# The second products of the last two experts in fp32, in an eight-core mixture-of-experts kernel

## The chip, the cores and the metric

The kernel runs on the 8 cores of one Trainium2 chip (two dies of four cores). Every core runs the same program on its own share of the data and no core talks to another. The metric is the device time of the slowest core in microseconds, as the median of several executions. The profile is one further execution, taken on the slowest core, here core 5.

## The reference

Two layers are computed on x of shape (2, 1024, 256) in fp32. Layer 0 is a gated recurrent layer (GRU with a condition vector) over 1024 steps, whose output h goes through a mixture of 14 experts. Layer 1 mixes the features by a normalised weight matrix and then runs a feed-forward net of 1024 inner features with ternary weights and activations rounded to integers. The part that the change touches is this:

```python
logits = x @ gate_w.T
probs = softmax(logits); top2_p, top2_i = top_k(probs, 2)
w = top2_p / maximum(top2_p.sum(-1), 1e-10)
hh = einsum('nd,edf->nef', x, w1) + b1          # first product: 256 -> 512, all 14 experts
hh = gelu(hh)
all_out = einsum('nef,efd->ned', hh, w2) + b2   # second product: 512 -> 256
moe_out = w[:, 0:1] * all_out[n, top2_i[:, 0]] + w[:, 1:2] * all_out[n, top2_i[:, 1]]
result = clip(x + moe_out, -100, 100)
```

## The kernel before, in words

Four cores share a batch row, and each has every fourth of its 1024 positions, so 256 tokens in two tiles of 128. The recurrent layer is solved by repeated sweeps over four blocks of 256 steps, in a loop that takes up the first half of the time. All 14 experts are then computed for all 256 tokens, and the gates (zero for the experts that were not chosen) weigh their outputs.

The expert stage is spread over four engines. SyncE loads each expert's weights (1 MB, w1 and w2 together) into one of eight slots: five in the tensor `main`, three in `head`. Expert 12 lies in the last slot of main, expert 13 in the first of head. Products of fp32 precision are made from fp16 halves: a value v is held as hi = fp16(v) and lo = fp16(v - hi), and a product is hi*hi + hi*lo + lo*hi, three fp16 products in place of one.

The weights' high parts are made by ScalarE (`high(e, which)`, line 731; `which` is 0 for w1 and 1 for w2), the low parts by VectorE (`low(e, which)`, line 1107). `LATER` (line 222) is the order in which the two do this; `done_at` turns it into semaphore counts.

TensorE runs, expert by expert, `up` (the first product, in two halves of 12 matmuls of 256 columns each, line 473) and `down` (the second product, 24 matmuls, line 486). The order written out at lines 521 to 539 is up(0), up(1), then down(e), up(e + 2) for each e. So the last are down(11), up(13), down(12), last_down.

ScalarE takes the first product from PSUM through the GELU into `hid` (fp32, line 741, four instructions of one 128-row piece each) and rounds each pair of pieces into `hid_hi` (line 746). VectorE then makes `hid_lo` (`hidden_low`, line 1103). There is one `hid`; `hid_hi` and `hid_lo` have two places each, for even and odd experts. So ScalarE waits, ahead of an expert's GELUs, for the low part of the expert before (`hid_made`) and for the second product of two experts before (`dn_made`).

VectorE's order in iteration e is: hidden_low(e + 1), low(e + 1, 1), low(e + 3, 0), accumulate(e) (line 1177: acc += gate * second product, once for each token tile), and from e = 5 on a piece of the preparation of layer 1's weights: `magnitudes` (line 1144), `weight_scales`, and from e = 8 nine steps of `ternary` (lines 1162, 1164, 1166), two for each expert and the last one with e = 12.

The last expert is different already. `last_down` (lines 490 to 501) has no fp16 parts: it takes `hid` and the loaded w2 as fp32 operands, 8 matmuls of 256 columns. Its gate is not divided by the scale of the fp16 weights. Behind it stand the clip to +-100 (line 1181), the residual sum (line 1183) and layer 1, whose first product is at line 545.

Of the kernel before, what the change touches and what calls it, by code (L numbers as in the profile page):

```python
# [5 lines left out]
P = 128  # L6
NB, T, D = 2, 1024, 256
KD = D // P
NE, FF = 14, 512
KF = FF // P  # L10
# [4 lines left out]
TOK = T // RES  # L15
# [34 lines left out]
ALU, ACT = mybir.AluOpType, mybir.ActivationFunctionType  # L50
# [7 lines left out]
def build(nc, a):  # L58
    ctx = ExitStack()
    with ctx:  # L60
        def sb(name, shape, dt=F32):
            return ctx.enter_context(nc.sbuf_tensor(name, shape, dt))

        cut = lambda buf, at, size: buf[:, at:at + size]
# [32 lines left out]
        b1_sb = sb("b1_sb", [P, NE, KF])  # L97
# [26 lines left out]
        room = sb("room", [P, 12324])  # L124
# [24 lines left out]
        own_states = lambda t: state32[:, 2 * t:2 * t + 2, :, RES:BL + 1:RES].rearrange("p b k t -> p k b t")  # L149
        hid = cut(room, 2064, KF * TOK).rearrange("p (f t) -> p f t", f=KF)  # L150
        hid_hi, hid_lo = (cut(room, 3088 + i * 1024, 1024).bitcast(F16).rearrange("p (b f t) -> p b f t", b=2, f=KF) for i in range(2))
        hT_hi, hT_lo = (sb(name, [P, KD, TOK], F16)[:] for name in ("hT_hi", "hT_lo"))
        of_half = lambda tile, t: tile[:, :, t * P:(t + 1) * P].rearrange("p k (b t) -> p k b t", b=2)
        hT_parts = lambda part, t: of_half((hT_hi, hT_lo)[part], t)
        acc, x1 = (cut(room, 5648 + i * 512, NT * D).rearrange("p (n d) -> p n d", n=NT) for i in range(2))
# [7 lines left out]
        lg, dl, ex, pr, pr2, eq, cd, sel1, sel, gate, gate_dn = (by_expert(i) for i in range(11))  # L163
# [20 lines left out]
        p_up = [banks[0:2], banks[2:4]]  # L184
# [3 lines left out]
        def p_dn(e, t):  # L188
            return banks[6][:, 0:D] if (e, t) == (NE - 1, 1) else banks[4 + e % 2][:, t * D:(t + 1) * D]
# [29 lines left out]

        LATER = [(2, 0), (3, 0)] + [p for e in range(2, NE - 1) for p in ((e, 1), (e + 2, 0)) if p[0] < NE]
        done_at = {p: i + 1 for i, p in enumerate(LATER)}

        block = ctx.enter_context(nc.Block())
# [67 lines left out]
        def _(pe):  # L293
            mm = nc.tensor.matmul
# [192 lines left out]
                                      start=(i + f == 0), stop=(i == 2 and f == KF - 1), skip_group_check=True)  # L487
                    last.then_inc(s["dn_made"], 1)

            def last_down():  # L490

                e = NE - 1
                w2 = w_raw(e, 1).rearrange("p (k c) -> p k c", k=KF)
                pe.wait_ge(ld_e[e], 16)
                pe.wait_ge(s["acc_made"], NT * (e - 1))
                pe.wait_ge(s["gelu_made"], KF * NE)
                for t in range(NT):
                    for f in range(KF):
                        last = mm(p_dn(e, t), hid[:, f, t * P:(t + 1) * P], w2[:, f], start=(f == 0), stop=(f == KF - 1),
                                  skip_group_check=True)  # L500
                    last.then_inc(s["dn_made"], 1)

# [20 lines left out]
            up(1, 0)  # L523
            up(1, 1)
            for e in range(NE):
                if e == NE - 1:
                    last_down()
                    break
                down(e)
                if e == 8:  # L530
                    weight_sums()
                if e == 1:
                    turn_gates()
                if e + 2 < NE:
                    up(e + 2, 0)
                if e == 1:
                    base()
                if e + 2 < NE:
                    up(e + 2, 1)

            pe.wait_ge(s["mix_chain"], KD)
            for k in range(KD):
                pe.wait_ge(s["x1_made"], k + 1)
                for t in range(NT):
                    last = mm(p_mix[t][:, 0:D], mix_y[:, k, t * P:(t + 1) * P], x1[:, k], start=(k == 0), stop=(k == KD - 1))
# [37 lines left out]
        def _(act):  # L583
            A = nc.scalar.activation
# [148 lines left out]
            def hidden(e):  # L733
                for half in range(2):
                    act.wait_ge(s["up_made"], 2 * e + half + 1)
                    if e:
                        act.wait_ge(s["hid_made"], e)
                    if e > 1:
                        act.wait_ge(s["dn_made"], NT * (e - 1))
                    for f in (2 * half, 2 * half + 1):  # L740
                        A(hid[:, f], p_up[e % 2][half][:, f % 2 * TOK:(f % 2 + 1) * TOK], ACT.Gelu, bias=b1_sb[:, e, f:f + 1],  # L741
                          scale=1.0 / PRE_SCALE).then_inc(s["gelu_made"], 1)
                    if e == NE - 1:
                        continue
                    act.wait_ge(s["gelu_made"], KF * e + 2 * half + 2)
                    A(hid_hi[:, e % 2, 2 * half:2 * half + 2], hid[:, 2 * half:2 * half + 2], ACT.Copy).then_inc(s["hid32_made"], 1)  # L746
# [14 lines left out]
            for e in range(2, NE):  # L761
                hidden(e)
                if e == 2:
                    act.wait_ge(s["gateT_made"], 1)
                    A(gateT, p_small[0:NE, P:P + TOK], ACT.Copy).then_inc(s["gateT_copied"], 1)
                if e < NE - 1:
                    high(e, 1)
                if e + 2 < NE:
                    high(e + 2, 0)
# [22 lines left out]
        def _(dve):  # L792
# [379 lines left out]
            def accumulate(e):  # L1172
                for t in range(NT):
                    dve.wait_ge(s["dn_made"], NT * e + (t + 1 if e == NE - 1 else NT))
                    if e:
                        dve.wait_ge(s["acc_made"], NT * (e - 1) + t + 1)
                    V.scalar_tensor_tensor(out=acc[:, t], in0=p_dn(e, t), scalar=(gate_dn if e < NE - 1 else gate)[:, t, e:e + 1], in1=acc[:, t],  # L1177
                                           op0=ALU.mult, op1=ALU.add).then_inc(s["acc_made"], 1)
                    if e == NE - 1:
                        dve.wait_ge(s["acc_made"], NT * e + t + 1)  # L1180
                        V.tensor_scalar(acc[:, t], acc[:, t], -100.0, 100.0, ALU.max, ALU.min).then_inc(s["clip_made"], 1)
                        dve.wait_ge(s["clip_made"], t + 1)
                        V.tensor_tensor(x1[:, t], x_res[:, t], acc[:, t], ALU.add).then_inc(s["x1_made"], 1)

            for e in range(1, NE):
                if e + 1 < NE - 1:
                    hidden_low(e + 1)
                    low(e + 1, 1)
                if e + 3 < NE:
                    low(e + 3, 0)  # L1190
                if e == 1:
                    dve.wait_ge(s["base_made"], 1)
                    V.tensor_copy(acc.rearrange("p n d -> p (n d)"), p_base[:, 0:NT * D]).then_inc(s["base_taken"], 1)  # L1193
                    dve.wait_ge(s["base_taken"], 1)
                    accumulate(0)
                accumulate(e)
                if e in (5, 6, 7):
                    if e == 5:
                        dve.wait_ge(s["ld_l1"], 16 * 3)
                    magnitudes(e - 5)  # L1200
                if e == 8:
                    weight_scales()
                if 8 <= e <= 12:
                    for n in range(2 * (e - 8), min(2 * (e - 7), 9)):
                        ternary(n)
# [122 lines left out]
```

## Time and profile before

| what | value |
|---|---|
| median of 3 runs | 243.14 us (243.11 to 243.47) |
| profiled execution | 243.21 us |
| its span on the slowest core (5) | 241.7 us |
| spans of the eight cores | 239.0 to 241.7 us |
| busy TensorE, VectorE, ScalarE | 77%, 81%, 67% of the span |
| expert loop on core 5, first `up` to the end of last_down | about 130 to 217 us |

The span is from the first to the last instruction of one core; the profiled execution's own time is 1.5 us longer. The expert loop is followed by some 24 us of layer 1, a chain in which mostly one engine works at a time. What an instruction is worth in the loop is to be read from which engine is waited for in the part of the loop in which it stands, and the end of the loop moves all that follows.

### The profile page before, as it was taken

The page shows a single profiled execution, that of the slowest core. Times are in us where ns is not written, and L with a number is a line of the kernel's source. Part 1 is how long each engine was busy: PE and PEld are TensorE (multiplying, and loading weights), DVE is VectorE, ACT ScalarE, POOL GpSimd, SP SyncE. Part 2 cuts the span into 40 slices and gives each one's busy share as a digit, 9 for nine tenths or more (in the row PEclk, how much of TensorE's full clock was granted, in tenths as well). Part 3 has the DMA queues.
Part 4 walks back from the last instruction along what each step waited for, and adds up shares of the span by engine and source line. Part 5 has one row for each costly group of instructions (what it writes and reads, how often), then busy time and mean ns, then how long its engine had stood idle before and what let it go on. Part 6 is the DMA issues. An engine that isn't in the chain of part 4 may idle for free.

```text
span 241.7 us, 4529 instructions; the slowest of 8 cores (239.0 to 241.7 us)
## 1 busy us (share of the span) xinstructions
PE 185.2 (77%) x1378; PEld 139.9 (58%) x1378; DVE 195.9 (81%) x360; ACT 161.7 (67%) x306; POOL 7.5 (3%) x21
## 2 busy tenths in 40 slices
PE   0265799998999967665429898999987878794834
PEld 0143466666888834432217686888876766682323
DVE  0477779999988999999974659778999999996482
ACT  2246878887788787766539877789987577401630
POOL 5000000000000000000003030000000000000000
PEclk9999999999999999999956999999999999999785
DMA  5999950000093000000002998446100000000001
GB/s 126 293 300 361 331 188 0 0 4 0 24 344 159 1 0 0 3 0 0 1 0 91 301 300 305 148 155 229 49 0 0 3 0 1 4 0 0 0 0 46
DMA packets 4515, 22.77 MB, mean 94 GB/s; under 512 B 894, under 2 KB 1292, under 8 KB 2316
## 3 DMA queue, kind: packets, MB, share of 16 engines
q1 hardware_dynamic: 4348, 22.47, 28.0%
q8 instruction: 12, 0.20, 0.4%
q14 instruction: 11, 0.09, 0.1%
q10 hardware_dynamic: 144, 0.01, 0.0%
HBM read 22.21 MB, written 0.26 MB: 93 GB/s over the span
## 4 chain that ended last, share of the span: by engine, by line
PE 39%; DVE 24%; issue 16%; ACT 15%; DMA 4%; DVEq 1%; ACTq 0%; SPq 0%; PEld 0%; PEldq 0%
PE bank L303 18%; PE bank L473 8%; PE bank L486 7%; DMA head<-in_first 4%; PE bank L298 3%; DVE w_split_sb L1107 3%; ACT room L741 3%; ACT w_split_sb L731 3%; ACT room L646 2%; DVE room L1177 2%; DVE room L957 2%; DVE room L1103 2%; DVE room L1032 2%; DVE room L963 1%; DVE room L1241 1%
## 5 line engine op out<-in xcount | busy, mean ns | idle before, releaser
L486 PE MATMUL bank<-w_split_sb,room 128*128 128x256 f16 x312 | 36.2, 272 | 7.2 <-DVE w_split_sb L1107 5.5
L646 ACT ACTIVATE room<-bank,vb_act 128x256 f32<-128x256 f32 x72 | 30.1, 474 | 14.7 <-PE bank L303 14.5
L303 PE MATMUL bank<-parts 128*128 128x256 f16 x192 | 28.9, 307 | 13.8 <-ACT parts L596 8.1
L486 PEld LDWEIGHTS bank<-w_split_sb,room 128*128 128x128 f16 x312 | 30.0, 98 | 12.4 <-issue 9.0
L473 PE MATMUL bank<-hT_hi,w_split_sb 128*128 128x256 f16 x224 | 35.0, 280 | 0.2 <-ACT room L746 0.2
L741 ACT ACTIVATE room<-bank,b_sb 128x256 f32<-128x256 f32 x56 | 23.1, 466 | 15.7 <-DVE room L1103 7.9
L303 PEld LDWEIGHTS bank<-parts 128*128 128x128 f16 x192 | 20.4, 109 | 18.9 <-issue 14.9
L303 PE MATMUL bank<-room,parts 128*128 128x256 f16 x144 | 21.5, 272 | 8.0 <-DVE room L1037 8.0
L298 PE MATMUL bank<-pre,ident_in 128*128 128x512 f16 x72 | 23.8, 385 | 4.4 <-DVE room L963 4.4
L473 PEld LDWEIGHTS bank<-hT_hi,w_split_sb 128*128 128x128 f16 x224 | 22.5, 101 | 3.6 <-issue 0.5
L303 PEld LDWEIGHTS bank<-room,parts 128*128 128x128 f16 x144 | 13.4, 97 | 17.8 <-issue 11.7
L303 PE MATMUL bank<-state,parts 128*128 128x256 f16 x160 | 23.6, 279 | 0.0
L1103 DVE TENSOR_TENSOR room<-room 128x1024 f16<-128x1024 f32 x13 | 15.9, 1221 | 8.0 <-ACT room L746 7.8
L473 PE MATMUL bank<-hT_lo,w_split_sb 128*128 128x256 f16 x112 | 22.1, 280 | 0.0
L876 DVE TENSOR_TENSOR_SCAN state<-keep,taken 128x515 f16<-128x515 f16 x16 | 19.6, 1227 | 0.2
L1107 DVE SCALAR_TENSOR_TENSOR w_split_sb<-main,w_split_sb 128x1024 f16<-128x1024 f32 x16 | 19.2, 1218 | 0.4 <-ACT w_split_sb L731 0.2
L303 PEld LDWEIGHTS bank<-state,parts 128*128 128x128 f16 x160 | 16.0, 100 | 5.1 <-issue 0.6
L746 ACT ACTIVATE room<-room 128x512 f16<-128x512 f32 x26 | 16.4, 630 | 2.4
L731 ACT ACTIVATE w_split_sb<-main 128x1024 f16<-128x1024 f32 x16 | 16.3, 1041 | 0.0
L957 DVE TENSOR_TENSOR_SCAN room<-room 128x515 f32<-128x515 f32 x12 | 14.7, 1226 | 0.7
L1177 DVE SCALAR_TENSOR_TENSOR room<-bank,room 128x256 f32<-128x256 f32 x28 | 12.3, 476 | 0.3 <-DVE room L1193 0.2
L473 PEld LDWEIGHTS bank<-hT_lo,w_split_sb 128*128 128x128 f16 x112 | 11.3, 101 | 1.6
(187 smaller groups left out, 285.9 us busy)
## 6 DMA issues: line engine op xcount, KB each, us to landing
main<-in_w SPq DMA_DIRECT2D x10, 1024.0 KB, 11.9
head<-in_w SPq DMA_DIRECT2D x4, 1024.0 KB, 9.0
head<-in_first SPq DMA_DIRECT2D x2, 768.0 KB, 9.8
head<-in_first SPq DMA_DIRECT2D x2, 512.0 KB, 8.6
pre<-in_wgT SPq DMA_DIRECT2D x1, 1024.0 KB, 14.6
pre<-in_wuT SPq DMA_DIRECT2D x1, 1024.0 KB, 15.1
pre<-in_wdT SPq DMA_DIRECT2D x1, 1024.0 KB, 18.6
head<-in_uw SPq DMA_DIRECT2D x1, 768.0 KB, 12.9
```

The costliest lines, as they stand in the source:

```text
L298: mm(sums(gt, n)[:], weights[:], pre[:, part, gt, n % NBL], start=(part == pieces[0]), stop=True, skip_group_check=True)
L303: last = mm(sum_m(gt, n, m), weights[:, gt, k, m * P:(m + 1) * P], values[:, k], start=(first and k + m == 0), stop=True, skip_group_check ...
L473: last = mm(p_up[e % 2][half][:, f % 2 * TOK:(f % 2 + 1) * TOK], w1_part(e, part)[:, k, f * P:(f + 1) * P], states[:, k], start=(i + k == ...
L486: last = mm(p_dn(e, t), values[:, e % 2, f, t * P:(t + 1) * P], w2_part(e, part)[:, f], start=(i + f == 0), stop=(i == 2 and f == KF - 1), ...
L646: last = A(values[:, n % of, m], sum_m(gt, n, m), ACT.Tanh, bias=vb_act[:, gt * KD + m:gt * KD + m + 1], scale=0.5 / SUM_SCALE)
L731: A(w_part(e, which, 0), w_raw(e, which), ACT.Copy, scale=W_SCALE).then_inc(s["hi_made"], 1)
L741: A(hid[:, f], p_up[e % 2][half][:, f % 2 * TOK:(f % 2 + 1) * TOK], ACT.Gelu, bias=b1_sb[:, e, f:f + 1], scale=1.0 / PRE_SCALE).then_inc(s ...
L876: V.tensor_tensor_scan(flat(state16[:, n % NBL])[:, 0:SPAN], flat(keep16[:, n % 3])[:, 0:SPAN], flat(taken16[:, n % 2])[:, 0:SPAN], 0.0, A ...
L957: V.tensor_tensor_scan(flat(state32[:, n % NBL])[:, 0:SPAN], flat(keep[:, n % 3])[:, 0:SPAN], flat(taken[:, n % 2])[:, 0:SPAN], 0.0, ALU.m ...
L1103: V.tensor_tensor(hid_lo[:, e % 2], hid, hid_hi[:, e % 2], ALU.subtract).then_inc(s["hid_made"], 1)
L1107: V.scalar_tensor_tensor(out=w_part(e, which, 1), in0=w_raw(e, which), scalar=W_SCALE, in1=w_part(e, which, 0), op0=ALU.mult, op1=ALU.subt ...
L1177: V.scalar_tensor_tensor(out=acc[:, t], in0=p_dn(e, t), scalar=(gate_dn if e < NE - 1 else gate)[:, t, e:e + 1], in1=acc[:, t], op0=ALU.mu ...
```

## The change

The second product of expert 12 is done as that of expert 13 was: 8 fp32 matmuls, with no high and low parts of its weights and of its activations. `last_down` becomes `down_whole(e)` for e = 12 and 13. ScalarE's `high(12, 1)` and its two roundings into hid_hi for expert 12 go, VectorE's `hidden_low(12)` and `low(12, 1)` go, and `LATER` is one entry shorter. The activations of expert 13 no longer go into `hid` but into a second fp32 place, `hid_whole[1]`, which lies over both places of `hid_hi`; expert 11 is the last that needs these. ScalarE's wait for `hid_made` ahead of expert 13's GELUs is for 12 (the low part of expert 11) in place of 13, and its wait for the second product of expert 11 is as it was. Gates of expert 12 are taken undivided.

```diff
+        FIRST_WHOLE = NE - 2
+        hid_whole = (hid, cut(room, 3088, 1024).rearrange("p (f t) -> p f t", f=KF))
...
-        LATER = [(2, 0), (3, 0)] + [p for e in range(2, NE - 1) for p in ((e, 1), (e + 2, 0)) if p[0] < NE]
+        LATER = [(2, 0), (3, 0)] + [p for e in range(2, NE - 2) for p in ((e, 1), (e + 2, 0))]
...
-            def last_down():
-
-                e = NE - 1
+            def down_whole(e):
+
                 w2 = w_raw(e, 1).rearrange("p (k c) -> p k c", k=KF)
                 pe.wait_ge(ld_e[e], 16)
                 pe.wait_ge(s["acc_made"], NT * (e - 1))
-                pe.wait_ge(s["gelu_made"], KF * NE)
+                pe.wait_ge(s["gelu_made"], KF * (e + 1))
                 for t in range(NT):
                     for f in range(KF):
-                        last = mm(p_dn(e, t), hid[:, f, t * P:(t + 1) * P], w2[:, f], start=(f == 0), stop=(f == KF - 1),
+                        last = mm(p_dn(e, t), hid_whole[e - FIRST_WHOLE][:, f, t * P:(t + 1) * P], w2[:, f], start=(f == 0), stop=(f == KF - 1),
                                   skip_group_check=True)
                     last.then_inc(s["dn_made"], 1)
...
             for e in range(NE):
-                if e == NE - 1:
-                    last_down()
-                    break
-                down(e)
+                if e < FIRST_WHOLE:
+                    down(e)
+                else:
+                    down_whole(e)
...
                     if e:
-                        act.wait_ge(s["hid_made"], e)
+                        act.wait_ge(s["hid_made"], min(e, FIRST_WHOLE))
...
-                        A(hid[:, f], p_up[e % 2][half][:, f % 2 * TOK:(f % 2 + 1) * TOK], ACT.Gelu, bias=b1_sb[:, e, f:f + 1],
+                        A((hid if e < NE - 1 else hid_whole[1])[:, f], p_up[e % 2][half][:, f % 2 * TOK:(f % 2 + 1) * TOK], ACT.Gelu, bias=b1_sb[:, e, f:f + 1],
                           scale=1.0 / PRE_SCALE).then_inc(s["gelu_made"], 1)
-                    if e == NE - 1:
+                    if e >= FIRST_WHOLE:
                         continue
...
-                if e < NE - 1:
+                if e < FIRST_WHOLE:
                     high(e, 1)
...
-                    V.scalar_tensor_tensor(out=acc[:, t], in0=p_dn(e, t), scalar=(gate_dn if e < NE - 1 else gate)[:, t, e:e + 1], in1=acc[:, t],
+                    V.scalar_tensor_tensor(out=acc[:, t], in0=p_dn(e, t), scalar=(gate_dn if e < FIRST_WHOLE else gate)[:, t, e:e + 1], in1=acc[:, t],
...
-                if e + 1 < NE - 1:
+                if e + 1 < FIRST_WHOLE:
                     hidden_low(e + 1)
                     low(e + 1, 1)
```

## Rows read from the trace of the kernel before

**Rows 1.** The page: busy shares, granted clock in 40 slices, chain by line.

```profile
PE 185.2 (77%) x1378; PEld 139.9 (58%) x1378; DVE 195.9 (81%) x360; ACT 161.7 (67%) x306; POOL 7.5 (3%) x21
PEclk9999999999999999999956999999999999999785
PE bank L303 18%; PE bank L473 8%; PE bank L486 7%; DMA head<-in_first 4%; PE bank L298 3%; DVE w_split_sb L1107 3%; ACT room L741 3%; ACT w_split_sb L731 3%; ACT room L646 2%; DVE room L1177 2%; DVE room L957 2%; DVE room L1103 2%; DVE room L1032 2%; DVE room L963 1%; DVE room L1241 1%
```

**Rows 2.** List of cores: span and mean granted TensorE clock.

```profile
core 3: 239.3 us, clock 0.962
core 4: 239.1 us, clock 0.950
core 5: 241.7 us, clock 0.956
```

**Rows 3.** Timeline, TensorE, core 5: start us, length us, line, xcount [idle before].

```profile
204.25 2.78 PE L486 MATMUL bank<-w_split_sb,room 128*128 128x256 f16 x24 [1.12 <-DVE w_split_sb L1107]
...
206.87 0.60 PE L473 MATMUL bank<-hT_hi,w_split_sb 128*128 128x256 f16 x4
...
210.91 2.78 PE L486 MATMUL bank<-w_split_sb,room 128*128 128x256 f16 x24 [1.26 <-DVE w_split_sb L1107]
...
213.52 3.62 PE L499 MATMUL bank<-head,room 128*128 128x256 f32 x16
```

**Rows 4.** Timeline, VectorE, core 5, 204 to 218 us.

```profile
204.94 0.87 DVE L1177 SCALAR_TENSOR_TENSOR room<-bank,room 128x256 f32<-128x256 f32 x2
...
207.05 1.23 DVE L1166 TENSOR_SCALAR parts<-pre 128x2048 bf16<-128x2048 f32 x1
208.19 1.22 DVE L1103 TENSOR_TENSOR room<-room 128x1024 f16<-128x1024 f32 x1
209.33 1.22 DVE L1107 SCALAR_TENSOR_TENSOR w_split_sb<-main,w_split_sb 128x1024 f16<-128x1024 f32 x1
210.46 0.87 DVE L1177 SCALAR_TENSOR_TENSOR room<-bank,room 128x256 f32<-128x256 f32 x2
211.25 1.28 DVE L1162 TENSOR_SCALAR pre<-pre,room 128x2048 f32<-128x2048 f32 x1
...
213.86 0.88 DVE L1177 SCALAR_TENSOR_TENSOR room<-bank,room 128x256 f32<-128x256 f32 x2
...
216.77 0.43 DVE L1183 TENSOR_TENSOR room<-x_res,room 128x256 f32<-128x256 f32 x1
217.32 0.48 DVE L1177 SCALAR_TENSOR_TENSOR room<-bank,room 128x256 f32<-128x256 f32 x1
```

**Rows 5.** All matmuls of line 499: duration ns min/median/max, first and last start.

```profile
L499 PE MATMUL bank<-head,room x16: 379/379/382, 213.5 to 216.8; 128*128 128x256 f32 x16
```

**Rows 6.** Timeline, ScalarE, core 5, 203 to 212 us.

```profile
203.83 0.63 ACT L746 ACTIVATE room<-room 128x512 f16<-128x512 f32 x1
204.37 0.82 ACT L741 ACTIVATE room<-bank,b_sb 128x256 f32<-128x256 f32 x2
...
205.82 1.04 ACT L731 ACTIVATE w_split_sb<-main 128x1024 f16<-128x1024 f32 x1
209.56 1.57 ACT L741 ACTIVATE room<-bank,b_sb 128x256 f32<-128x256 f32 x4 [2.70 <-DVE room L1103]
```

**Rows 7.** Timeline, first mix product: the rows are cores 3, 4 and 5.

```profile
215.10 1.10 PE L545 MATMUL bank<-room 128*128 128x256 f32 x4 [0.20 <-DVE room L1183]
...
214.51 1.10 PE L545 MATMUL bank<-room 128*128 128x256 f32 x4 [0.20 <-DVE room L1183]
...
217.34 1.10 PE L545 MATMUL bank<-room 128*128 128x256 f32 x4 [0.20 <-DVE room L1183]
```

**Rows 8.** Windows of core 5: us, busy TensorE (xcount), granted clock, DMA share, GB/s.

```profile
160.00:170.00 10.00, 10.00 (x94) 1.00 0.60 212
...
213.50:217.00 3.50, 3.50 (x18) 1.00 0.00 0
...
224.00:225.00 1.00, 1.00 (x4) 0.50 0.00 0
```

## The prediction

> **What bounds the kernel now.** I read first the page's busy shares, clock and chain by line [rows 1]. VectorE is busy 81% of the span, TensorE 77%, ScalarE 67%, so no engine is the bound by itself; work is handed between three engines. The chain gives PE L473 8% and PE L486 7% (the experts' two products), and DVE L1107 3% (the low parts of the weights). Then the list of cores [rows 2]: the slowest is core 5 with 241.7 us, core 4 has 239.1. All steps below are read on core 5.
>
> The timeline of TensorE at the end of the expert loop [rows 3] shows what is to be changed. The second product of expert 11 starts at 204.25 us, both halves of expert 13's first product follow with no gap at 206.87. Then TensorE is idle: the second product of expert 12 starts at 210.91, after 1.26 us put down to DVE L1107. Right behind it, at 213.52, comes expert 13's fp32 product. The spacing is read from the starts: 24 fp16 products from 204.25 to 206.87, 2.62 us; 24 more (up(13)) therefore end their stream at 206.87 + 2.62 = 209.49; 24 more from 210.91 to 213.52, 2.61 us. So on the path from 209.49 to 213.52 there are 4.03 us: 1.42 of wait (the 1.26 of the row and 0.16 in which the modelled end of the last matmul still counts as busy), and 2.61 of products. The same row with 24 records and 1.26 us of idle time is at this place on every one of the eight cores, so the gap belongs to the program and not to core 5.
>
> What ends it is on VectorE [rows 4]: ternary step L1166 at 207.05, then `hidden_low(12)` (L1103) at 208.19 for 1.22 us, then `low(12, 1)` (L1107) at 209.33 for 1.22 us, so to 210.55; 0.36 us later TensorE goes on.
>
> **The change, part by part.** (1) Price of the new product. `last_down` issues 2 token tiles by 4 pieces, 8 products of 256 columns, and one row shows them as 16 records of 379 ns, busy 3.62 us in all [rows 5]. An fp32 product thus takes two records. The last starts at 213.52 + 3.62 - 0.38 = 216.76, so the spacing is 3.24 / 15 = 0.216 us, and 16 take 3.46 us. The product of expert 12 takes the same form and size, with its weights in another part of SBUF; I take 3.46 us for it too. It was 2.61, so TensorE's work grows by 0.85 us. Its bounds would be 16 records at the 109 ns of an fp16 one (1.74 us, 0.87 less than now) and 16 that don't overlap (16 x 0.379 = 6.06 us, 3.45 more); the row is of the very operation and I take it.
>
> The Trainium skill (Perfetto Trace Analysis, Engine Utilization) puts the output rate of FP32_LOW_HIGH at half the bf16 rate. By that rule as an estimate, 8 products of 256 columns would be worth 16 fp16 ones, about 1.74 us, and the change would bring 0.87 more from work in place of costing 0.85. The row disagrees: two records at 216 ns each make an fp32 product four times the 109 ns of an fp16 one, and the measurement decides.
>
> (2) What no longer stands before it. Removed on ScalarE: two copies L746 of 0.63 us and `high(12, 1)` (L731), 1.04 us [rows 6]; on VectorE `hidden_low(12)` and `low(12, 1)`, 2.44 us [rows 4]; no DMA changes, none is moved past another in SP's queue, and POOL is not touched. The new product of expert 12 waits for four other things. Its GELUs: the second pair starts at 204.37, behind a copy, and ends at 205.19 in the kernel before [rows 6]; without the copy it comes no later. That is 4.3 us ahead of 209.49. `acc_made` of expert 10: L1177 twice from 204.94, done at 205.81. The load of expert 12's weights: ScalarE already reads them at 205.82. TensorE's own order: the first products of expert 13. Only the last is late, so expert 12 starts at 209.49, 1.42 us earlier, and nothing is late in place of L1107.
>
> (3) Expert 13's product. It starts when expert 12's ends, if its GELUs are there. Now these start only at 209.56, with 2.70 us of idle time put down to L1103 [rows 6], and take 1.57 us. With their own place over hid_hi they wait for the second product of expert 11 (done 207.1) and for up(13), whose halves end at about 208.3 and 209.6; four GELUs then end at about 210.6. Needed at 209.49 + 3.46 = 212.95: 2.3 us of cover. If ScalarE had still waited for a low part there would be none of this, but that step of VectorE is gone. The other wait is `acc_made` of expert 11: VectorE is free of L1166 at 208.28 and does L1177 twice in 0.87 us, so by 209.2, again well ahead of 212.95. Now it is at 210.46 behind the two low parts.
>
> (4) VectorE behind it. It then has ternary steps 6 and 7 (1.28 and 1.23 us) till about 211.7 and waits for expert 12's product, ready at 212.95 + 0.17 drain + 0.18 of signal = 213.30. Before it took it at 213.86 [rows 4], 0.34 after the start of the last product, so the relation is kept. From there on the order is L1177 twice, L1166, L1177, clip, sum: it lasts 3.34 us (213.86 to 217.20) beside the 3.62 us of the last product, and the next L1177 at 217.32 comes 0.18 after that product's end at 217.14. VectorE is only 0.12 us short of being the later one here, but it is moved by the same amount and stays there.
>
> **The sum.** TensorE from 209.49: before 1.42 + 2.61 = 4.03 us to the start of the last product, after 3.46. The gain is 0.57 us. Everything later hangs on the last product and is moved by it. Span 241.7 - 0.57 = 241.1; the profiled execution took 243.21 with 1.5 us around its span, so 242.64; the median before, 243.14, is 0.07 below the profiled time, and 243.14 - 0.57 = 242.57. I say 242.6 us. That is 0.23% less, and the line that a measurement of this kernel can draw against no change is about 0.2%, or 0.49 us: the gain is just over it.
>
> **Rivals.** (a) The tail takes part of it back or adds to it. From the first mix product (L545) to the end of the span core 4 takes 239.1 - 214.51 = 24.6 us, core 3 239.3 - 215.10 = 24.2 [rows 2, 7], core 5 241.7 - 217.34 = 24.4, with the same work. The granted clock falls at different places there: on core 5 it is still 1.00 at 213.50 to 217.00 and 0.50 at 224.00 to 225.00 [rows 8]. The tail moves by 0.57 us against these places, and the time is a maximum over four cores close together. That is worth 0.2 either way around my value, and up to 0.4 against it where the slowest core meets the worst of them: gain 0.17 to 0.37, 242.8 to 243.0, which reads as no change. For it: the differences are seen. Against it: the slowest core already has a middle tail, so it is as likely to win.
>
> (b) Slower: the granted clock falls inside the fp32 work. Now 3.6 us of fp32 records stand there, afterwards 7 us in a row. A fall from 2.4 to 1.2 GHz doubles the spacing: if all of the last product runs low, the price is 3.46 us and the time 243.14 - 0.57 + 3.46 = 246.0. It decides from 0.57 us of full speed work on, that is, as soon as the last 3 of the 32 fp32 records run low. Against it: core 5 has 1.00 through all of its fp32 product and for 6 us more, in which TensorE does far less [rows 1, 8], and the 1.26 us gap that is removed was idle time ahead of it.
>
> The Trainium skill (TensorE: Matmul & The Clock Gate, Part 1: The HAM clock gate) has a rule that speaks against denser work: with three or more cores of a die in dense matmuls the clock may go to 13/16. Here TensorE would be solid from 204.25 to 216.4, and 12.2 us of it at 13/16 would cost 2.8 us, an estimate, to 245.4. The trace disagrees: from 160 to 170 us TensorE is busy for all of 10 us at 1.00 [rows 8], as it is on the other seven cores.
>
> (c) The product of expert 12 starts at 209.49 but its own work is dearer than the row, by operands in another place: at 0.25 us per record it would take 4.0 and the gain be gone, 243.1. Nothing in the profile speaks for this beside the bound in (1).
>
> **Chances.** My forecast, a gain of 0.57 give or take 0.25, 242.3 to 242.8: 0.62. (a) in its part against it, 242.8 to 243.0: 0.22. (a) in its part for it, a gain over 0.8, 242.0 to 242.3: 0.06. (c): 0.04. (b): 0.03, with the rule of 13/16 in it. That the start of expert 12 is still held by something I count as ready: 0.03, 243.1 or a little over. Of the first case some five sixths lies beyond 0.2%, with the 0.06 above that is 0.57 for faster; slower is (b) and a part of (c) and of the last, 0.05; the rest, 0.38, is the same. The range 242.0 to 243.1 leaves out (b) and the edges.
>
> **What would show it.** Right: no gap of TensorE between L473 of expert 13 and the first new fp32 record; 32 fp32 records, 16 with weights in main and 16 in head, spaced 216 ns, 6.9 us in all; 12 instructions of L1103 in place of 13, one fewer of L1107 and of L731, two fewer of L746; VectorE idle about 1.6 us before it takes expert 12's sum. Wrong: a gap there with ACT L741 or DVE L1177 as its end (2 or 3); a spacing over 250 ns (1); a granted clock under 1.00 between 209 and 217 us (b); or the last product 0.57 us earlier against the start of expert 11's, with the tail longer by as much (a).

## The result, and the profile after

The changed kernel takes 0.9965 of the time of the kernel before (95% interval 0.9949 to 0.998), medians 242.4 and 243.4 us: about 0.85 us less, between 0.5 and 1.2. The forecast was 0.57 us less. In 69 of 162 executions whose clocks are on record some cores, always in pairs (0 and 1, 2 and 3, and so on), had a lower granted clock, and the time was 247.6 to 259.1 us; the ratios, stage lengths and means here leave these executions and cores out, the two medians do not (without them they are 242.39 and 243.14 us).

From the page of the kernel after (busy shares; granted clock in tenths; chain by line):

```profile
span 239.8 us, 4501 instructions; the slowest of 8 cores (237.2 to 239.8 us)
PE 184.8 (77%) x1370; PEld 140.3 (59%) x1370; DVE 193.6 (81%) x358; ACT 159.6 (67%) x303; POOL 7.5 (3%) x21
...
PEclk9999999999999999999956999999999999999787
...
PE bank L306 17%; PE bank L476 9%; PE bank L489 8%; DMA head<-in_first 3%; PE bank L301 3%; ACT room L743 3%; ACT w_split_sb L733 3%; ACT room L648 2%; DVE w_split_sb L1109 2%; DVE room L959 2%; DVE room L1034 2%; PE bank L501 1%; DVE room L965 1%; DVE room L1179 1%; DVE room L1105 1%
```

Beside [rows 1], TensorE has 8 records fewer (24 fp16 ones left, 16 fp32 ones came), VectorE 2 fewer, ScalarE 3. The profiled execution itself took 241.37 us, which is the shortest of its nine; what that has to do with the change comes below. The line numbers have moved: L473 is now L476, L486 L489, L499 L501, L731 L733, L741 L743, L1103 L1105, L1107 L1109, L1162, L1164, L1166 are L1164, L1166, L1168, and L1177 is L1179.

The timeline of TensorE after, core 3, at the place of [rows 3]:

```profile
203.69 2.78 PE L489 MATMUL bank<-w_split_sb,room 128*128 128x256 f16 x24 [1.12 <-DVE w_split_sb L1109]
...
206.31 0.60 PE L476 MATMUL bank<-hT_hi,w_split_sb 128*128 128x256 f16 x4
...
208.93 3.62 PE L501 MATMUL bank<-main,room 128*128 128x256 f32 x16
...
212.38 3.62 PE L501 MATMUL bank<-head,room 128*128 128x256 f32 x16
```

The last two rows have no idle time in front. From the start of expert 11's second product to that of expert 13's it is 212.38 - 203.69 = 8.69 us; before it was 213.52 - 204.25 = 9.27 [rows 3]. The fp32 product of expert 12 takes 212.38 - 208.93 = 3.45 us, and 208.93 - 203.69 = 5.24 are two fp16 products back to back. VectorE and ScalarE at the same place [rows 4, 6]; the first fence of the kernel after is VectorE:

```profile
207.63 0.87 DVE L1179 SCALAR_TENSOR_TENSOR room<-bank,room 128x256 f32<-128x256 f32 x2
...
209.80 1.23 DVE L1166 TENSOR_SCALAR pre<-pre 128x2048 f32<-128x2048 f32 x1
212.72 0.88 DVE L1179 SCALAR_TENSOR_TENSOR room<-bank,room 128x256 f32<-128x256 f32 x2 [1.69 <-PE bank L501]
```

and this is ScalarE:

```profile
202.34 1.57 ACT L743 ACTIVATE room<-bank,b_sb 128x256 f32<-128x256 f32 x4 [1.61 <-DVE room L1105]
207.99 0.84 ACT L743 ACTIVATE room<-bank,b_sb 128x256 f32<-128x256 f32 x2 [4.07 <-PE bank L476]
...
209.30 0.84 ACT L743 ACTIVATE room<-bank,b_sb 128x256 f32<-128x256 f32 x2 [0.47 <-PE bank L476]
```

VectorE takes expert 11's sum at 207.63, well ahead of 212.38, and then has 1.69 us with nothing to do, waiting for TensorE where TensorE had waited for it. The four GELUs of expert 12 stand together (the copy between them is gone) and end at 203.91, 5 us before they are needed. Expert 13's GELUs follow each half of its first product and end at 210.14, 2.2 us ahead of their use.

The clock in the same stretch, core 3 (us, busy TensorE, granted clock, DMA share, GB/s):

```profile
209.00:216.00 7.00, 7.00 (x33) 1.00 0.00 1
216.00:217.00 1.00, 0.80 (x4) 1.00 0.00 0
```

Seven microseconds of fp32 records in a row did not bring the clock down from 2.4 GHz.

### The profile page after: what moved, and what is told of

Read it like the earlier page. It is cut to its first block, busy times and chain, and to the rows that moved or that the text cites. A ratio compares the mean times of both kernels' runs of the same rounds, so it can differ in the third digit from the quotient of the medians.

```text
span 239.8 us, 4501 instructions; the slowest of 8 cores (237.2 to 239.8 us)
## 1 busy us (share of the span) xinstructions
PE 184.8 (77%) x1370; PEld 140.3 (59%) x1370; DVE 193.6 (81%) x358; ACT 159.6 (67%) x303; POOL 7.5 (3%) x21
## 4 chain that ended last, share of the span: by engine, by line
PE 41%; DVE 21%; issue 16%; ACT 15%; DMA 3%; DVEq 1%; ACTq 0%; SPq 0%; PEld 0%; PEldq 0%
PE bank L306 17%; PE bank L476 9%; PE bank L489 8%; DMA head<-in_first 3%; PE bank L301 3%; ACT room L743 3%; ACT w_split_sb L733 3%; ACT room L648 2%; DVE w_split_sb L1109 2%; DVE room L959 2%; DVE room L1034 2%; PE bank L501 1%; DVE room L965 1%; DVE room L1179 1%; DVE room L1105 1%
## 5 line engine op out<-in xcount | busy, mean ns | idle before, releaser
L489 PE MATMUL bank<-w_split_sb,room 128*128 128x256 f16 x288 | 33.4, 272 | 6.4 <-DVE w_split_sb L1109 4.2
L476 PE MATMUL bank<-hT_hi,w_split_sb 128*128 128x256 f16 x224 | 34.7, 279 | 0.3 <-ACT room L748 0.3
L743 ACT ACTIVATE room<-bank,b_sb 128x256 f32<-128x256 f32 x56 | 23.2, 467 | 17.6 <-PE bank L476 12.4
L489 PEld LDWEIGHTS bank<-w_split_sb,room 128*128 128x128 f16 x288 | 27.7, 98 | 11.1 <-issue 7.9
L301 PE MATMUL bank<-pre,ident_in 128*128 128x512 f16 x72 | 23.7, 383 | 4.4 <-DVE room L965 4.4
L476 PEld LDWEIGHTS bank<-hT_hi,w_split_sb 128*128 128x128 f16 x224 | 22.4, 101 | 3.5 <-issue 0.5
L476 PE MATMUL bank<-hT_lo,w_split_sb 128*128 128x256 f16 x112 | 21.9, 278 | 0.0
L1105 DVE TENSOR_TENSOR room<-room 128x1024 f16<-128x1024 f32 x12 | 14.7, 1221 | 8.0 <-ACT room L748 7.8
L1109 DVE SCALAR_TENSOR_TENSOR w_split_sb<-main,w_split_sb 128x1024 f16<-128x1024 f32 x15 | 18.0, 1219 | 0.4 <-ACT w_split_sb L733 0.2
L748 ACT ACTIVATE room<-room 128x512 f16<-128x512 f32 x24 | 15.1, 630 | 2.2
L733 ACT ACTIVATE w_split_sb<-main 128x1024 f16<-128x1024 f32 x15 | 15.2, 1040 | 0.0
L1179 DVE SCALAR_TENSOR_TENSOR room<-bank,room 128x256 f32<-128x256 f32 x28 | 12.3, 477 | 2.0 <-PE bank L501 1.7
L476 PEld LDWEIGHTS bank<-hT_lo,w_split_sb 128*128 128x128 f16 x112 | 11.2, 100 | 1.5
```

The lines of the kernel that those rows point to most:

```text
L301: mm(sums(gt, n)[:], weights[:], pre[:, part, gt, n % NBL], start=(part == pieces[0]), stop=True, skip_group_check=True)
L476: last = mm(p_up[e % 2][half][:, f % 2 * TOK:(f % 2 + 1) * TOK], w1_part(e, part)[:, k, f * P:(f + 1) * P], states[:, k], start=(i + k == ...
L489: last = mm(p_dn(e, t), values[:, e % 2, f, t * P:(t + 1) * P], w2_part(e, part)[:, f], start=(i + f == 0), stop=(i == 2 and f == KF - 1), ...
L733: A(w_part(e, which, 0), w_raw(e, which), ACT.Copy, scale=W_SCALE).then_inc(s["hi_made"], 1)
L743: A((hid if e < NE - 1 else hid_whole[1])[:, f], p_up[e % 2][half][:, f % 2 * TOK:(f % 2 + 1) * TOK], ACT.Gelu, bias=b1_sb[:, e, f:f + 1], ...
L1105: V.tensor_tensor(hid_lo[:, e % 2], hid, hid_hi[:, e % 2], ALU.subtract).then_inc(s["hid_made"], 1)
```

## The experiments

**How the sizes are read.** A time of eight cores is a maximum, and its noise (0.2 to 0.5% here) is as large as the effects. So beside the ratio I give the length of the expert stage in each profile: from the start of the first `up` to the start of the second mix product (the second row of line 545, or of the line that it has there), a mean over the cores. It was 91.09 us in the kernel before (all eight within 91.04 to 91.27) and 90.52, 90.60 and 90.60 in three profiles of the changed one. The mean is over six cores for wait_only and whole3, over four for fp32_only and over eight elsewhere.

| kernel | expert stage, us | against before | ratio of the times (95%) |
|---|---|---|---|
| before | 91.09 | | |
| after, three profiles | 90.52, 90.60, 90.60 | -0.57, -0.49, -0.49 | 0.9965 (0.9949 to 0.998) |
| wait_only | 89.73 | -1.36 | 0.9907 (0.987 to 0.9943) |
| fp32_only | 91.91 | +0.82 | none |
| one_place | 92.65 | +1.56 | 1.0031 (0.9988 to 1.0075) |
| before_order | 90.68 | -0.41 | 0.9968 (0.9953 to 0.9982) |
| before_order_end | 89.77 | -1.32 | 0.995 (0.993 to 0.9969) |
| after_order | 89.38 | -1.71 | 0.9932 (0.9912 to 0.9952) |
| whole3 | 90.11 | -0.98 | 0.994 (0.9907 to 0.9973) |
| before_order2 | 89.31 | -1.78 | 0.9898 (0.9845 to 0.9952) |
| after_order2, two profiles | 88.01, 88.07 | -3.08, -3.02 | 0.9854 (0.9835 to 0.9874), 0.9851 (0.98 to 0.9901) |

**The change again (after_again, after_third).**

> The changed kernel once more, beside the kernel before. My theory: the change is worth the wait of TensorE ahead of expert 12's second product (1.42 us) less the longer product (0.85 us), 0.57 us in all: ratio 0.9977. Rival (relief): fewer instructions on ScalarE and VectorE help elsewhere too, and the 0.9965 of the first comparison is the true size, -0.85 us. In the trace of either: 8.69 to 8.70 us from the start of expert 11's second product to the start of expert 13's, against 9.27 before; from the first mix product to the end of the span 24.2 to 24.6 us by my theory, clearly under 24 on most cores by the rival.

> The changed kernel a third time, on another chip than the first comparison, for its size alone. My theory, 0.57 us: 0.9977. The relief rival, 0.85 us: 0.9965. The traces so far bear 0.57 out from the start of expert 11's second product on, so I lean to the first.

Neither gave a ratio, as only two times of each could be used (242.54 and 245.56; 242.98 and 243.68 us, beside 242.87 to 245.98 and 243.05 to 245.03 of the kernel before). Their profiles say what was asked: the stage is 0.49 us shorter both times, and on every core of both the last product starts 8.68 to 8.71 us after expert 11's. So inside the expert loop there is no relief beyond the two terms of the sum. The other sign gave no clear answer: from the first mix product to the end of the span it is 23.5 to 23.7 us on four cores of after_again and 24.4 to 24.6 on the other four, in after_third 23.5 and 23.7 on two cores and 24.1 to 24.5 on six, and 24.2 to 24.6 in the kernel before.

**The first term alone (wait_only).** The low parts of expert 12 are not made:

```diff
-                    pe.wait_ge(s["lo_made"], done_at[e, 1])
-                pe.wait_ge(s["hid_made"], e + 1)
+                    pe.wait_ge(s["lo_made" if e < NE - 2 else "hi_made"], done_at[e, 1])
+                if e < NE - 2:
+                    pe.wait_ge(s["hid_made"], e + 1)
+                else:
+                    pe.wait_ge(s["hid32_made"], 2 * e + 2)
...
-                        act.wait_ge(s["hid_made"], e)
+                        act.wait_ge(s["hid_made"], min(e, NE - 2))
+                    if e == NE - 1:
+                        act.wait_ge(s["hid32_made"], 2 * e)
...
-                if e + 1 < NE - 1:
+                if e + 1 < NE - 2:
```

> The kernel before, with expert 12's second product still 24 fp16 matmuls, but the low parts of its weights and activations are not made (hidden_low(12) and low(12, 1) are left out, and the matmuls take those of expert 10 that still lie there), so it waits for the high parts alone. This is the first term of the sum by itself. My theory: expert 12's product starts right behind the first products of expert 13, 1.42 us earlier, and the time falls by 1.42 us: 0.9942. The relief rival: 1.42 and the 0.28 more of the first comparison, 1.7 us, 0.993. If something else were late in place of L1107, less than 1 us.

TensorE, core 0 (three second products in a row, the last with no idle time in front):

```profile
204.65 2.78 PE L489 MATMUL bank<-w_split_sb,room 128*128 128x256 f16 x24 [1.12 <-DVE w_split_sb L1112]
...
209.88 2.78 PE L489 MATMUL bank<-w_split_sb,room 128*128 128x256 f16 x24
212.50 3.62 PE L502 MATMUL bank<-head,room 128*128 128x256 f32 x16
```

212.50 - 204.65 = 7.85 us against 9.27: 1.42 us, the first term to the hundredth. The stage gives 1.36. Nothing else was late in place of L1107. The times gave more, 0.9907, with an interval that just reaches the 0.9942 expected.

**The second term alone (fp32_only).** The changed kernel, but `LATER`, `high`, `hidden_low` and `low` treat expert 12 as before, and its product waits for them:

```diff
+                if e == FIRST_WHOLE:
+                    pe.wait_ge(s["lo_made"], done_at[e, 1])
+                    pe.wait_ge(s["hid_made"], e + 1)
...
-                if e + 1 < FIRST_WHOLE:
+                if e + 1 < NE - 1:
```

> The changed kernel, but ScalarE and VectorE make all high and low parts of expert 12 as before, and its fp32 product and the GELUs of expert 13 wait for them as before. This is the second term of the sum by itself. My theory: the start of expert 12's product is where it was, the product is 3.46 us in place of 2.61, and the time rises by 0.85 us: 1.0035. The relief rival says the same here, as nothing is relieved. Were an fp32 product worth only two fp16 ones, it would fall by 0.87 us: 0.9964.

Core 0: expert 11's second product, and expert 12's fp32 one behind the wait:

```profile
201.78 2.78 PE L489 MATMUL bank<-w_split_sb,room 128*128 128x256 f16 x24 [1.12 <-DVE w_split_sb L1112]
208.32 3.69 PE L504 MATMUL bank<-main,room 128*128 128x256 f32 x16 [1.15 <-DVE w_split_sb L1112]
```

The stage is 0.82 us longer, against 0.85. The two terms, +0.82 and -1.36, add up to -0.54, and the change was measured at -0.49 to -0.57. "Worth two fp16 products" would have been a shorter stage and falls.

**The second place of the activations (one_place).** Expert 13's GELUs write `hid` and wait for `dn_made` of expert 12:

```diff
-                        act.wait_ge(s["dn_made"], NT * (e - 1))
+                        act.wait_ge(s["dn_made"], NT * (e if e == NE - 1 else e - 1))
...
-                        A((hid if e < NE - 1 else hid_whole[1])[:, f], ...
+                        A(hid[:, f], ...
```

> The changed kernel, but the activations of expert 13 go into the one place hid, so that its GELUs wait for expert 12's fp32 product. It asks what the second place is worth. My theory: GELUs start 0.35 us after the last record's start of expert 12's product is drained, take 1.57 us, and expert 13's product starts about 2.1 us after expert 12's has ended: 1.55 us later than in the kernel before, 1.0064. A rival, that the second place matters little as ScalarE overlaps the product half by half, gives under 0.5 us over the changed kernel, at most 1.000.

Core 7: TensorE, two second products:

```profile
209.16 3.62 PE L501 MATMUL bank<-main,room 128*128 128x256 f32 x16
214.60 3.69 PE L501 MATMUL bank<-head,room 128*128 128x256 f32 x16 [1.81 <-ACT room L743]
```

The stage is 1.56 us longer than before, as expected (1.55); 2.1 us are what the overlaid place is worth, and without it the change would have been a loss of the stage. The times ratio, 1.0031, does not rule out no change.

**Is it the wait, or VectorE's work? (before_order, before_order_end)** Both are the kernel before, all fp16, with only the place of the ternary steps moved:

```diff
-                if 8 <= e <= 12:
-                    for n in range(2 * (e - 8), min(2 * (e - 7), 9)):
-                        ternary(n)
+                for n in {8: (0, 1), 9: (2, 3), 10: (4,), 11: (5, 6, 7), 12: (8,)}.get(e, ()):
+                    ternary(n)
```

> The kernel before, with only the order of VectorE's ternary steps changed: one of the two steps of expert 10 is done with expert 11. hidden_low(12) and low(12, 1) come 1.25 us earlier and all fp16 products stay. It asks whether the wait alone was the prize, or VectorE's work. My theory: the wait of expert 12's product goes (its start 1.25 us earlier, idle under 0.2 us), but VectorE has the same work to do before it takes expert 12's sum, so this stays where it was and the first mix product comes at most 0.1 us earlier against the start of expert 11's second product: 0.9998. Rival (TensorE's gap alone decides): all of 1.25 us, 0.9949.

> The same, and the last ternary step is moved behind the residual sum of the last expert, where VectorE waits for the mix products. My theory: VectorE's chain in front of the first mix product is 1.2 us shorter, so the mix products come 1.1 us earlier, and the step costs 0.3 us behind them, as it is longer than the wait there: 0.8 us in all, 0.9967. Rival (TensorE's gap alone): no difference to the kernel with the first move, or slower.

(before_order_end has `13: (8,)` in place of `12: (8,)`.) TensorE of before_order, core 4:

```profile
204.58 2.78 PE L486 MATMUL bank<-w_split_sb,room 128*128 128x256 f16 x24 [1.12 <-DVE w_split_sb L1107]
209.90 2.78 PE L486 MATMUL bank<-w_split_sb,room 128*128 128x256 f16 x24
212.52 3.62 PE L499 MATMUL bank<-head,room 128*128 128x256 f32 x16
217.38 1.10 PE L545 MATMUL bank<-room 128*128 128x256 f32 x4 [1.24 <-DVE room L1183]
```

The wait ahead of expert 12's product is gone, and nearly as long a one, 1.24 us, stands ahead of the first mix product: TensorE was 1.33 us earlier and then waited for VectorE. Of the 1.25 us of the rival only 0.41 are seen in the stage. That is still more than the 0.1 that I expected, and VectorE's timeline of the same core shows from where:

```profile
206.06 1.21 DVE L1164 TENSOR_SCALAR pre<-pre 128x2048 f32<-128x2048 f32 x1
207.19 1.22 DVE L1103 TENSOR_TENSOR room<-room 128x1024 f16<-128x1024 f32 x1
...
213.91 0.87 DVE L1177 SCALAR_TENSOR_TENSOR room<-bank,room 128x256 f32<-128x256 f32 x2
```

A ternary step followed by other work takes 207.19 - 206.06 = 1.13 us from start to start, one followed by the next ternary step, which waits for it, 1.3 to 1.4 (212.76 - 211.38 in the same trace). So expert 12's sum comes 213.91 - 204.58 = 9.33 us after the start of expert 11's product, and not 9.61 as before [rows 3, 4]. I had taken VectorE's work as a fixed sum; its order is worth some 0.2 us here, and in the last 0.1 VectorE had been waiting for TensorE before (213.86 - 212.63 = 1.23 there for a step that takes 1.15 here). In before_order_end VectorE's chain is short by one step, both gaps are gone, and the stage falls by 1.32, where I had 0.8: no second fp32 product, and more than the change brings. The step in its new place cost only some 0.1 us there, where I had 0.3: on core 2 the first reduction of the mix starts 218.72 - 204.52 = 14.20 us after expert 11's second product, 1.20 less than the 15.40 of the kernel before, and the second mix product is 1.33 earlier.

**More of both (after_order, after_order2, whole3, before_order2).** In after_order the ternary steps lie as (0, 1), (2), (3, 4), (5, 6, 7), (8) behind experts 8 to 12; in after_order2 and before_order2 as (0), (1), (2, 3), (4, 5, 6), (7), (8) behind experts 8 to 13. whole3 has `FIRST_WHOLE = NE - 3`, `hid_whole[(e - FIRST_WHOLE) % 2]`, and in `up` a wait for `gelu_made` of expert 11 where it had none of its rounded parts.

> The changed kernel, with one ternary step of expert 9 done with expert 10, and one of 10 with 11. VectorE now waits 1.7 us for expert 12's sum, which has room for it. My theory: low(11, 1) comes 1.2 us earlier, the idle time of 1.12 us ahead of expert 11's second product goes to under 0.1, and VectorE still waits about 0.7 us ahead of expert 12's sum: 1.2 us less than the changed kernel, 0.9927 of the kernel before. Rival: the move makes another wait (VectorE late for expert 12's sum), under 0.5 us.

> The changed kernel with the ternary steps moved further: one each with experts 8 and 9, two with 10, three with 11, one with 12, the last behind the last residual sum. My theory: the waits ahead of the second products of experts 10 and 11 both go (2.7 us together), TensorE runs without a gap from expert 11's first product on, and 0.3 us are paid at the mix products: about 3.1 us under the kernel before, 0.987. VectorE has only 0.3 us to spare by my count, so the rival is that it becomes late for the sums of experts 11 and 12: then 1.5 to 2.5 us, 0.990 to 0.994.

> The next step of the same idea: expert 11's second product is fp32 too, its activations in hid, those of expert 12 over hid_hi, those of 13 in hid again. My theory: the wait of 1.28 us ahead of expert 11's second product goes (idle 1.12 in the rows), its product grows by 0.85 us, 0.44 us net, and TensorE runs without a gap from expert 10's second product on: 1.0 us under the kernel before, 0.9958. Rival: the GELUs of expert 12 or 13 are late in their new places, no gain over the changed kernel.

> The kernel before, with the ternary steps in the order of the kernel with the most moves (0, 1, 2 and 3, 4 to 6, 7, 8 with experts 8 to 13), and expert 12's product fp16. It asks what the change is worth once the order is good. My theory: VectorE has 2.4 us more to do, so expert 12's product waits about 1.2 us for its low part, and VectorE comes 1.7 us later to its sum: about 1.3 us over the same order with the change, 0.9907 of the kernel before. Rival: the fp32 product costs 0.85 us of TensorE and nothing else matters, then this one is faster than that with the change, 0.982.

> The changed kernel with all ternary moves, once more, beside the three others: 0.9854 as before, and 1.3 us under the same order without the change by my theory, 0.85 us over it by the rival.

after_order: 1.14 to 1.22 us less in the stage than the changed kernel, as expected. whole3: 0.41 to 0.49 less than the changed kernel (0.44 expected), so expert 11 in fp32 also trades a wait for 0.85 us of TensorE and keeps the rest. after_order2 is the fastest kernel here, 0.9854 and 0.9851 of the kernel before. On its core 1 the waits from 186 to 214 us are these (waiter <- waited for: us in total, times, longest):

```profile
ACT room L743 <- PE bank L476: 7.4, 6, 3.2
...
DVE room L1179 <- PE bank L501: 0.7, 1, 0.7
PE bank L547 <- DVE room L1185: 0.6, 2, 0.4
```

TensorE waits for nobody before the mix products; VectorE has 0.7 us to spare. I had 3.1 us and the stage gives 3.08 and 3.02; the ratios give 3.5, with intervals that hold 3.1. Without the fp32 product and in the same order, before_order2, core 5:

```profile
207.90 2.78 PE L486 MATMUL bank<-w_split_sb,room 128*128 128x256 f16 x24 [1.12 <-DVE w_split_sb L1107]
210.51 3.62 PE L499 MATMUL bank<-head,room 128*128 128x256 f32 x16
215.37 1.10 PE L545 MATMUL bank<-room 128*128 128x256 f32 x4 [1.24 <-DVE room L1183]
```

both waits are back, and its stage is 1.24 to 1.30 us longer than with the change (expected 1.3). The rival, that the fp32 product costs 0.85 us net there, falls.

## Why the prediction was right, and where it was not

The time, 242.4 us, is inside the range (242.0 to 243.1) and beside the 242.6 forecast; the gain, 0.85 us by the ratio, is half as large again as the 0.57 of the sum.

- Step (1), price of the fp32 product: 3.46 us forecast, 3.45 in the trace after; +0.85 against +0.82 of fp32_only. Right.
- Step (2), the wait of 1.42 us goes and nothing is late in its place: 5.24 us between the starts of expert 11's and 12's second products, 1.42 in wait_only. Right.
- Step (3), expert 13's GELUs and expert 11's sum have cover: 2.2 us measured for the first (2.3 forecast). one_place shows that this cover is the overlay's doing and that 2.1 us hang on it. Right.
- Step (4), VectorE waits 1.6 us and then keeps its place: 1.69 measured. Right for the change. That VectorE's work is the same in any order, which I carried into the experiments, was wrong by some 0.2 us in before_order.
- Rival (b), the lower clock: 1.00 in all of the 7 us. The rule of 13/16 in the Trainium skill (TensorE: Matmul & The Clock Gate, Part 1: The HAM clock gate) did not show here either. The level itself does occur in this case: core 4 of fp32_only has 0.81 from 134 us on, some 80 us before the place of the change, as in the line below, while cores 0 to 3 of the same profile have 1.00 there. So the gap that the change removed doesn't bring it about, and the prediction's "the trace disagrees" holds for the profile that it was read from, not for every execution.

```profile
160.00:170.00 10.00, 10.00 (x79) 0.81 0.49 150
```

- Rival (c) falls with step (1).
- Rival (a), the tail, is where the size was off. I had cores differing by 0.4 us and called 0.2 either way its worth. The traces show more.

The profiled executions differ by 243.21 - 241.37 = 1.84 us, and the expert stages by 0.57. Most of the rest stands behind the mix products: from the start of the second one to the end of the span the mean over the cores was 22.90 us in the profile before (22.66 to 23.09) and 22.16 in that after (21.45 to 22.92). The two ends of this are core 0 of either. Windows of core 0 before (a clock between 0.50 and 1.00 is here the mean of a window in which it changed):

```profile
222.50:225.50 3.00, 3.00 (x12) 0.81 0.00 0
...
228.50:231.50 3.00, 0.89 (x9) 0.82 0.00 0
231.50:234.50 3.00, 2.79 (x16) 0.50 0.00 0
234.50:237.50 3.00, 1.89 (x9) 0.50 0.15 48
```

and after:

```profile
221.75:224.75 3.00, 3.00 (x9) 0.56 0.00 0
...
227.75:230.75 3.00, 1.18 (x13) 1.00 0.00 0
230.75:233.75 3.00, 1.38 (x16) 1.00 0.00 0
233.75:236.75 3.00, 0.78 (x8) 1.00 0.26 87
```

The code is the same there. Before, the transposes and the last products run at 1.2 GHz; after, at 2.4 GHz. The 8 matmuls of the last product in the timelines, first before, then after:

```profile
234.94 1.86 PE L579 MATMUL bank<-parts,main 128*128 128x256 bf16 x8 [0.41 <-ACT main L788]
```

```profile
233.50 1.03 PE L581 MATMUL bank<-parts,main 128*128 128x256 bf16 x8 [0.61 <-ACT main L790]
```

Over the cores of all fourteen profiles the tail went from 21.44 to 23.09 us. Up to the last instruction of VectorE, cores with the falls of the clock at the same places agree within some 0.1 us; the output transfers behind it can differ by more. Where the clock falls is not set by the change: in the two further profiles of the changed kernel the tail was 22.51 and 22.68 on average. So the profiled execution's extra is mostly where the clock fell in that execution.

Another part comes from a place that neither the sum nor the rivals looked at: instructions come to the core by DMA too (queue q8). First the line of the kernel before's page, then core 3 of the kernel before from 233 to 240 us; then the page's line after, and core 3 after from 234 to 241 us:

```profile
q8 instruction: 12, 0.20, 0.4%
...
q8 instruction: 1, 0.02, 1.0%
...
out<-main SPq DMA_DIRECT2D x2, 128.0 KB, 2.5
```

```profile
q8 instruction: 11, 0.18, 0.3%
...
out<-main SPq DMA_DIRECT2D x2, 128.0 KB, 1.7
```

The kernel before fetches a twelfth block of 16 KB on every core while its outputs are being written, and its first output transfer lands 2.6 to 3.2 us after its issue. The changed kernel has 28 instructions fewer, eleven blocks and no fetch there, and the transfer takes 1.7 us. The three kernels that only reorder the kernel before have the twelfth block and the long transfer as well (2.6 to 3.3 us), and no other kernel here has either. The prediction's "no DMA changes" holds for the kernel's own transfers alone. The last transfer, which ends the span, is hardly touched on most cores, but on cores 3, 4 and 6 of the profile before it takes 0.4 to 0.6 us longer: from the last instruction of VectorE to the end of the span the mean is 2.28 us there, 2.11 in that after, and 2.13 to 2.23 in the three reorderings.

The 0.28 us between the 0.85 of the times and the 0.57 of the loop are not noise alone. The span of each core is on record for every execution of the changed kernel, and for those of the kernel before in the later comparisons. The mean is 240.32 us before (364 spans) and 239.53 after (162), 0.79 less, or 0.66 to 0.92 when whole executions are drawn anew. Relief of ScalarE and VectorE doesn't explain it, as fp32_only relieves neither and shows it too: its mean span is 0.48 us longer (0.23 to 0.71), its stage 0.82. The three reorderings have nearly none of it: their spans are shorter by 0.01 to 0.09 us more than their stages, those of the seven other profiles with eleven blocks by 0.11 to 0.52. So it lies outside the expert stage. The measured delay of the last transfer is up to 0.2 us of it; how the rest divides between the missing fetch and the falls of the clock is not shown, as no run here changed one of them alone.

The chance of 0.57 for faster by over 0.2% was rather low for such steady rows, though 0.49 us, the gain of the stage in two of three profiles, is just that line.

## What to carry to other kernels

Where TensorE waits for the splitting of fp32 operands and VectorE is the busiest engine, fp32 operands taken whole buy VectorE's time with TensorE's: here 1.42 us of wait for 0.85 us of products, and only because the activations had a second place. First look at what stands ahead of the late instruction on the late engine: moving two steps that nobody was waiting for brought 1.32 us with no new arithmetic, and the change with more such moves 3.1. After each such move read again who waits for whom, as the gap goes to the next handover when the engine's total was the bound.

## What the runs showed of the hardware

An fp32 product of 256 columns is two records at 216 ns, four times the 109 ns of an fp16 one, with the weights in main as in head. The tail, 22 us in which TensorE works in bursts, is 1.6 us longer or shorter, mostly by where in it the granted clock falls to 1.2 GHz, two times on most cores; this is nearly three times the 0.57 us of the loop. And the cut of a few instructions can take a block out of the program's own fetch: where that block was fetched beside an output transfer of 128 KB, the transfer took 2.6 to 3.3 us in place of 1.7.
